# A two-layer graph kernel with contiguous input blocks, x loaded ahead of the adjacency, squares of y of six groups on ScalarE, and a new order of the work

**Profiler page.** One profiled execution on the slowest core, in us unless ns is written; L12 is line 12 of the kernel. 1 busy time (PEld: TensorE's weight loads), 2 busy tenths in 40 slices (PEclk: granted clock), 3 DMA queues, 4 the chain that ended last, 5 costly groups with the idle time before them and its releaser, 6 DMA issues.

```text
span 134.2 us, 3478 instructions; the slowest of 8 cores (129.9 to 134.2 us)
## 1 busy us (share of the span) xinstructions
PE 109.9 (82%) x1062; PEld 90.0 (67%) x1062; DVE 115.6 (86%) x353; ACT 89.5 (67%) x191; POOL 39.0 (29%) x42
## 2 busy tenths in 40 slices
PE   0143979899399999999893998999999929999990
PEld 0122343476389998999692996989999514778980
DVE  0757699997999899999999699999999947879953
ACT  2115179999489999999899378967988145335100
POOL 4051474653163311000007660070000990500000
PEclk9999999999869999999999599999999995999999
DMA  3788999992393096890022008100000000000002
GB/s 85 179 245 241 327 349 297 339 359 107 77 272 125 19 269 217 220 295 8 0 76 88 2 6 189 46 0 5 0 0 7 0 0 0 5 0 0 5 0 81
DMA packets 10966, 15.23 MB, mean 114 GB/s; under 512 B 579, under 2 KB 8900, under 8 KB 9924
## 3 DMA queue, kind: packets, MB, share of 16 engines
q1 hardware_dynamic: 10512, 14.62, 36.1%
q10 hardware_dynamic: 436, 0.39, 0.8%
HBM read 14.75 MB, written 0.26 MB: 112 GB/s over the span
## 4 chain that ended last, share of the span: by engine, by line
PE 36%; DVE 21%; issue 17%; DMA 8%; ACT 8%; POOL 4%; SPq 1%; DVEq 1%; ACTq 0%; POOLq 0%
DMA rows<-x_keys 8%; PE S L375 5%; PE S L377 5%; PE S L376 5%; PE O L410 5%; PE O L412 5%; PE O L414 5%; DVE wts_lo L722 4%; POOL key_scale L903 4%; PE O L405 3%; ACT wts L510 3%; DVE squares L647 3%; DVE wts L715 2%; DVE squares_y L685 2%; DVE rows L615 2%
## 5 line engine op out<-in xcount | busy, mean ns | idle before, releaser
L715 DVE TENSOR_TENSOR wts<-adj,wts 128x1024 f32<-128x1024 f32 x32 | 38.8, 1217 | 4.1 <-ACT wts L517 4.0
L410 PE MATMUL O<-vals,wts 128*128 128x129 f16 x176 | 32.3, 227 | 2.3 <-DVE wts_lo L722 2.3
L517 ACT ACTIVATE wts<-S,key_scale 128x256 f32<-128x256 f32 (+1 forms) x52 | 23.1, 538 | 14.4 <-PE O L414 7.1
L412 PE MATMUL O<-vals,wts 128*128 128x128 f16 x176 | 32.2, 224 | 0.0
L414 PE MATMUL O<-vals,wts_lo 128*128 128x129 f16 x176 | 32.1, 225 | 0.0
L375 PE MATMUL S<-q_T,keys 128*128 128x256 f16 (+1 forms) x92 | 27.4, 298 | 3.0 <-ACT wts L517 2.9
L377 PE MATMUL S<-q_T,keys 128*128 128x256 f16 (+1 forms) x92 | 27.4, 298 | 0.0
L376 PE MATMUL S<-q_T,keys 128*128 128x256 f16 (+1 forms) x92 | 27.4, 298 | 0.0
L722 DVE TENSOR_TENSOR wts_lo<-wts 128x1024 f16<-128x1024 f32 x22 | 26.5, 1218 | 0.0
L903 POOL TENSOR_TENSOR key_scale<-sq_len,neg_half 128x4 f32<-128x4 f32 x8 | 14.4, 1803 | 40.7 <-DVE sq_len L692 40.7
L510 ACT ACTIVATE wts<-S,key_scale 128x256 f32<-128x256 f32 (+1 forms) x52 | 23.3, 532 | 0.6 <-PE S L377 0.6
(11 more groups left out here) (84 smaller groups left out, 139.1 us busy)
## 6 DMA issues: line engine op xcount, KB each, us to landing
adj<-adjT SPq DMA_DIRECT2D x8, 1024.0 KB, 14.1
rows<-y_keys SPq DMA_DIRECT2D x8, 256.0 KB, 3.9
y_T<-yT SPq DMA_DIRECT2D x8, 256.0 KB, 4.2
rows<-x_keys SPq DMA_DIRECT2D x7, 256.0 KB, 11.4
out<-x_res ACTq DMA_DIRECT2D x2, 128.0 KB, 1.7
x_res<-x_own SPq DMA_DIRECT2D x1, 128.0 KB, 2.6
x_res<-x_own ACTq DMA_DIRECT2D x1, 128.0 KB, 2.8
w_T<-WT SPq DMA_DIRECT2D x1, 64.0 KB, 11.5
```

The costliest lines, as they stand in the source:

```text
L410: nc.tensor.matmul(o, hi[:, c], v[:, 0, 0:D + 1], start=first and j == 0 and u % HALF == 0, stop=False, skip_group_check=True)
L412: nc.tensor.matmul(o[:, 0:D], hi[:, c], v[:, 1, 0:D], start=False, stop=False, skip_group_check=True)
L517: last = nc.scalar.activation(e[:, c], S[i % 2][:, c], ACT.Exp, scale=key_scale[1][:, t0 + j:t0 + j + 1])
L715: nc.vector.tensor_tensor(w, adj[:, t0:t0 + n, u0 * P:(u0 + un) * P], w, ALU.mult).then_inc(wts_ready, 1)
```

**Timings so far.**

| | before |
|---|---|
| time, median of 3 | 135.11 us (134.77 to 136.22) |
| profiled execution, its time / span of its slowest core | 135.7 us / 134.2 us |
| spans of the 8 cores | 129.9 to 134.2 us |
| PE busy | 109.9 us (82%) |
| VectorE busy | 115.6 us (86%) |
| ScalarE busy | 89.5 us (67%) |
| GpSimd busy | 39.0 us (29%) |
| chain that ended last | PE 36%, DVE 21%, issue 17%, DMA 8%, ACT 8%, POOL 4% |

**Task.**

```python
h = relu(layernorm(x))                                  # 4096 x 128
A = exp(8 * tanh((h @ h.T) / (|h| |h|.T) * b / 8)) * adj
x = x + (A / A.sum(-1) @ h) @ W.T + bias
h = relu(layernorm(x))
P = softmax(l2norm(h) @ l2norm(y).T + (1 - adj) * -1e10)
x = x + 0.5 * (P @ y) + 0.5 * h
```

**Modification.** The host lays x, y, y transposed and the adjacency out in blocks, so that each transfer of a group reads one contiguous block of DRAM. SyncE's list gets a table of its own: all seven x groups are issued first, then the adjacency blocks, with the y groups and y transposed after or between them. The sum of squares of y is on ScalarE for groups 2 to 7 (before: 4, 5 and 6) and on VectorE for groups 0 and 1. The beats of nearly all work change. The diff also adds options that are not used at these settings: WARM_FIRST and WARM_SECOND are 0 and the warm list is empty, F32_KEYS and F32_VALUES name the same three groups as F32_GROUPS = 3 did, and square_x on ScalarE is None throughout; one small memset on VectorE (idle) is new.

```diff
 TENSOR_AT = dict(
-    turn_keys=[None, 4, 4, 33, 46, 54, 69, 72],
-    turn_att=[107, 136],
-    project=[110, 143],
-    turn_q1=[124, 161],
-    products=[35, 44, 52, 59, 71, 76, 93, 93, 96, 96, 100, 117, 120, 120, 126, 131, 159, 163, 180, 184, 194,
-        200, 219, 231, 237, 240, 256, 257, 286, 286, 287, 287],
+    warm=[],
+    turn_keys=[None, 4, 6, 29, 47, 49, 67, 67],
+    turn_att=[104, 138],
+    project=[111, 143],
+    turn_q1=[124, 164],
...
 SCALAR_AT = dict(
-    rectify_x=[None, None, -1, None, None, None, None, None],
-    split_x=[None, None, None, 7, 35, 39, 49, 59],
-    copy_q0=[-52],
-    split_q0=[-10],
-    copy_keys=[None, 7, 11, 24, 41, 54, 61, 68],
-    exps=[7, 23, 23, 29, 36, 45, 52, 57, 64, 77, 82, 94, 99, 110, 112, 122, None, None, None, None, None, None,
-        None, None, None, None, None, None, None, None, None, None],
-    split_yT=[72, 97, 123, 123, 126, 133, 153, 178],
-    split_yv=[72, 101, 115, 126, 126, 162, 210, 213],
-    square_y=[None, None, None, None, 142, 180, 198, None],
-    copy_att=[100, 128],
-    copy_att_T=[102, 135],
-    split_q1=[123, 155],
-    values_0=[-59],
+    square_x=[None, None, None, None, None, None, None, None],
+    rectify_x=[None, None, -24, None, None, None, None, None],
+    split_x=[None, None, None, 1, 36, 38, 42, 49],
+    copy_q0=[-57],
+    split_q0=[-27],
+    copy_keys=[None, -17, -1, 23, 43, 43, 58, 68],
+    exps=[12, 16, 29, 39, 40, 50, 52, 58, 71, 75, 82, 93, 102, 110, 118, 120, None, None, None, None, None,
+        None, None, None, None, None, None, None, None, None, None, None],
+    split_yT=[72, 92, 106, 121, 126, 127, 131, 148],
+    split_yv=[112, 124, 139, 156, 177, 178, 178, 300],
+    square_y=[None, None, 99, 120, 127, 136, 164, 201],
...
 VECTOR_AT = dict(
...
-    low_q0=[-21],
-    stats_x=[None, -58, -58, -45, -18, 5, 18, 36],
-    mean_x=[None, -57, -57, -38, -12, 7, 24, 39],
-    var_x=[-60, -51, -45, -30, -2, 10, 29, 42],
-    norm_x=[None, -36, -30, -21, 1, 17, 37, 50],
-    square_x=[None, -25, -21, -2, 6, 25, 39, 58],
-    low_x=[None, None, None, -3, 24, 31, 43, 52],
-    sum_y=[58, 70, 81, 88, None, None, None, 204],
-    max_y=[111, 111, 120, 123, 132, 197, 197, 222],
+    low_q0=[-34],
+    stats_x=[None, -70, -70, -64, -56, -56, -24, -1],
+    mean_x=[None, -69, -69, -62, -43, -40, -17, 2],
+    var_x=[-70, -68, -67, -59, -32, 5, 5, 11],
+    norm_x=[None, -64, -64, -45, 6, 9, 13, 27],
+    square_x=[None, -60, -34, -14, 10, 17, 27, 40],
+    low_x=[None, None, None, -18, 10, 12, 35, 35],
+    sum_y=[35, 66, None, None, None, None, None, None],
+    max_y=[58, 101, 101, 120, 130, 132, 156, 221],
-    make_q0=[-57],
+    make_q0=[-67],
...
 POOL_AT = dict(
-    rstd_x=[-46, -45, -45, -22, 26, 78, 80, 98],
-    inv_x=[-59, -5, 11, 28, 34, 90, 122, 147],
-    inv_y=[158, 174, 176, 228, 246, 261, 287, 287],
-    rstd_1=[212, 279],
-    len_1=[169, 231],
+    rstd_x=[-59, -38, -35, -22, 32, 70, 86, 165],
+    inv_x=[-63, 7, 50, 96, 111, 189, 197, 204],
+    inv_y=[222, 222, 238, 266, 266, 297, 297, 300],
+    rstd_1=[230, 271],
+    len_1=[221, 270],
+)
+
+DMA_AT = dict(
+    x=[None, -55, -18, -11, -11, 5, 16, 44],
+    adj=[45, 45, 85, 88, 92, 98, 101, 175],
+    w=[-14],
+    y=[99, 146, 153, 199, 204, 214, 214, 218],
+    yT=[72, 181, 262, 262, 262, 283, 287, 287],
 )
...
             def load_x(g):
-                sp.dma_start(rows[:, group(g), 0:D], x_keys[:, group(g), :]).then_inc(x_in[g], 16)
+                sp.dma_start(rows[:, group(g), 0:D], x_keys[g]).then_inc(x_in[g], 16)
 
             def load_adj(g):
-                sp.dma_start(adj[:, group(g), :], adjT[:, group(g), :]).then_inc(adj_in[g], 16)
-
-            sp.dma_start(x_res[:, 0:GT // 2, :], x_own[:, 0:GT // 2, :]).then_inc(x_in[0], 16)
-            load_x(1)
-            load_x(2)
-            load_adj(0)
-            load_x(3)
-            load_adj(1)
-            for g in range(4, NG):
-                load_x(g)
-                load_adj(g - 2)
-            sp.dma_start(w_T[:, :], WT).then_inc(w_in, 16)
-            for g in range(NG):
-                if g < NF:
+                sp.dma_start(adj[:, group(g), :], adjT[g]).then_inc(adj_in[g], 16)
+
+            def load_w():
+                sp.dma_start(w_T[:, :], WT).then_inc(w_in, 16)
+
+            def load_y(g):
+
+                if fp32_values(g):
                     sp.wait_ge(products_done, last_with[g] + 1)
                 else:
                     sp.wait_ge(*split_low(g))
                 sp.wait_ge(x_ss, g + 1)
-                sp.dma_start(rows[:, group(g), 0:D], y_keys[:, group(g), :]).then_inc(y_in[g], 16)
+                sp.dma_start(rows[:, group(g), 0:D], y_keys[g]).then_inc(y_in[g], 16)
+
+            def load_yT(g):
                 if g >= YSLOTS:
                     sp.wait_ge(yT_lo, g - YSLOTS + 1)
-                sp.dma_start(y_T[:, g % YSLOTS, :], yT[:, cols(g)]).then_inc(yT_in[g], 16)
-                if g < 2:
-                    load_adj(NG - 2 + g)
+                sp.dma_start(y_T[:, g % YSLOTS, :], yT[g]).then_inc(yT_in[g], 16)
+
+            sp.dma_start(x_res[:, 0:GT // 2, :], x_own[:, 0:GT // 2, :]).then_inc(x_in[0], 16)
+            for beat in BEATS:
+                for g in due(DMA_AT["x"], beat):
+                    load_x(g)
+                for g in due(DMA_AT["adj"], beat):
+                    load_adj(g)
+                for _ in due(DMA_AT["w"], beat):
+                    load_w()
+                for g in due(DMA_AT["y"], beat):
+                    load_y(g)
+                for g in due(DMA_AT["yT"], beat):
+                    load_yT(g)
...
-    two_layers(nc, dram("x_keys", [P, N // P, D]), dram("x_own", [P, Q // P, D]), dram("y_keys", [P, N // P, D]),
-               dram("yT", [D, N]), dram("adjT", [P, N // P, Q]), dram("WT", [D, D]), dram("bias", [D]), dram("b", [1]),
+    G, T = N // Q, Q // P
+    two_layers(nc, dram("x_keys", [G, P, T, D]), dram("x_own", [P, T, D]), dram("y_keys", [G, P, T, D]),
+               dram("yT", [G, D, Q]), dram("adjT", [G, P, T, Q]), dram("WT", [D, D]), dram("bias", [D]), dram("b", [1]),
                dram("out", [P, Q // P, D], "ExternalOutput"))
...
     tiles = lambda a: np.ascontiguousarray(a.reshape(-1, P, a.shape[1]).transpose(1, 0, 2))
+    groups = lambda a: np.ascontiguousarray(a.reshape(-1, Q // P, P, a.shape[1]).transpose(0, 2, 1, 3))
...
-        maps.append({"x_keys": tiles(xc), "x_own": tiles(xc[:Q]), "y_keys": tiles(yc),
-                     "yT": np.ascontiguousarray(yc.T), "adjT": tiles(adj[c * Q:(c + 1) * Q][:, order].T),
+        maps.append({"x_keys": groups(xc), "x_own": tiles(xc[:Q]), "y_keys": groups(yc),
+                     "yT": np.ascontiguousarray(yc.reshape(-1, Q, D).transpose(0, 2, 1)),
+                     "adjT": groups(adj[c * Q:(c + 1) * Q][:, order].T),
```

More of the change, by code:

```diff
@@ L36 @@
 SPLIT_FROM = (12, 20)
-F32_GROUPS = 3
 F32_STEPS = (16, 17, 20, 31)
-TENSOR_AT = dict(
-    turn_keys=[None, 4, 4, 33, 46, 54, 69, 72],
-    turn_att=[107, 136],
-    project=[110, 143],
-    turn_q1=[124, 161],
-    products=[35, 44, 52, 59, 71, 76, 93, 93, 96, 96, 100, 117, 120, 120, 126, 131, 159, 163, 180, 184, 194,
-        200, 219, 231, 237, 240, 256, 257, 286, 286, 287, 287],
+F32_KEYS = (0, 1, 2)
+F32_VALUES = (0, 1, 2)
+WARM = 4
+WARM_FIRST = 0
+WARM_SECOND = 0
+TENSOR_AT = dict(
+    warm=[],
[3 more added lines that the diff above has]
+    turn_q1=[124, 164],
+    products=[32, 44, 50, 54, 67, 67, 84, 84, 101, 101, 102, 122, 123, 123, 126, 135, 153, 167, 182, 185, 207,
+        215, 219, 219, 237, 242, 261, 269, 282, 291, 297, 300],
@@ L68 @@
+    split_yT=[72, 92, 106, 121, 126, 127, 131, 148],
+    split_yv=[112, 124, 139, 156, 177, 178, 178, 300],
+    square_y=[None, None, 99, 120, 127, 136, 164, 201],
+    copy_att=[99, 130],
+    copy_att_T=[103, 135],
+    split_q1=[125, 157],
+    values_0=[-35],
 )
 VECTOR_AT = dict(
-    low_yT=[73, 102, 123, 127, 129, 130, 166, 187],
-    low_yv=[92, 123, 123, 123, 146, 201, 227, 244],
-    low_q0=[-21],
-    stats_x=[None, -58, -58, -45, -18, 5, 18, 36],
-    mean_x=[None, -57, -57, -38, -12, 7, 24, 39],
@@ L85 @@
-    sum_1=[95, 128],
-    residual=[98, 129],
-    stats_1=[100, 130],
-    mean_1=[102, 130],
[L89 to L96, removed]
-    make_q0=[-57],
+    low_keys=[None, None, None, None, None, None, None, None],
+    low_yT=[88, 95, 109, 126, 126, 126, 128, 182],
+    low_yv=[125, 125, 148, 158, 169, 197, 217, 247],
+    low_q0=[-34],
@@ new lines @@
+    stats_x=[None, -70, -70, -64, -56, -56, -24, -1],
[4 more added lines that the diff above has]
+    low_x=[None, None, None, -18, 10, 12, 35, 35],
+    scale_x=[-62, -44, -13, 21, 33, 33, 53, 62],
+    sum_y=[35, 66, None, None, None, None, None, None],
+    max_y=[58, 101, 101, 120, 130, 132, 156, 221],
+    low=[None, None, None, None, None, None, 58, 59, 75, 77, 87, 91, 97, 111, 112, 123, None, None, 153, 165,
```

(126 more changed lines are left out.)

3 lines of the change are left out of this document (removed).

**Outcome.** The edit saved 6.1% of the run time.

The kernel after took 126.97 us (median of 4, 126.39 to 128.10) against 135.17 us before: ratio 0.939, 95% interval 0.931 to 0.948. The forecast was 129.6 us with a range of 126.5 to 133.0.

A forecast was written before the change was run, and what follows sets the result against it. The prediction took VectorE to bound the kernel through most of its length. From 135.1 us it took 3 (start), 1.5 (squares) and 1.5 (late stall), giving 129.1; with 0.5 for new waits, 129.6 us, range 126.5 to 133.0.

The forecast's parts named there:

- Late wait: At 109.16 us: ScalarE's 4.65 us wait for GpSimd's power ends, as groups 5 and 6 are squared earlier; counted 1.5 us.
- Start: Kernel start: with x groups queued first, VectorE's x waits go and first tanh comes at about 15 us; counted 3 us.
- Squares: Squares of y go from five groups on VectorE to two, taking 2.6 us off VectorE; counted 1.5 us.
- The way to the other side: Adjacency blocks 2 to 7 or extra squares hold up ScalarE's tanh mid-kernel: 136.5 us; slower by over 1%: 0.04.
- the 0.5 us taken off for new waits: Half a microsecond allowed for new small waits of the changed order, raising the forecast from 129.1 to 129.6 us.

**Why the prediction held, and where its steps were off.**

**The main causes.** Two parts of the change make 8.0 of the 9.4 us that the whole change gains on one chip. They were put into the kernel before by themselves: issuing all x groups before the adjacency blocks gave 132.5 us for 135.9; taking the squares and maxima of y groups 5 and 6 earlier gave 131.3 us for 135.4; both together gave 127.9 us for 135.9, beside 126.5 us for the whole change.

**Late wait: cause right, size too small.** The forecast said that ScalarE's wait of 4.65 us for GpSimd's power (its inverse root of the squared lengths of y group 5) would end, and counted 1.5 us. Ended alone, it gave 4.1 us. The count was read from a window that cut the stall in two: from 100 to 110 us TensorE idles 1.9 us, but from 105 to 115 it idles 2.9 us, and there its granted clock is 0.83 on average instead of 1.00, after the idle time, on all eight cores; part of the stretch is at 1.2 GHz instead of 2.4. By an estimate from that mean, 10 x 0.17 = 1.7 us of full-speed work is lost at most, as the slow stretch may have begun while TensorE still idled. Together that is up to 4.6 us, near the 4.1 measured. With the wait gone TensorE is busy 10.00 of these 10 us at 1.00.

**What makes that wait.** The forecast named late squares and a power of 5.00 us, and did not ask why this power took five times as long as the shortest ones (1.0 us). Both were needed here. With the squares early the power still took 4.73 us, but nobody waited for it in the late stretch. And the power had run while VectorE went through 3.9 us of TENSOR_TENSOR instructions back to back; it ended 1.1 us after they did. With VectorE's squares of y group 7 (0.85 us) put between the late maxima and the next such instruction, and nothing else changed, the power took 1.01 us and ScalarE's wait for it was gone; but then the power of group 7 took 6.99 us instead of 1.85 and made ScalarE wait 4.77 us, so the time stayed at 135.1 us. In the new order, squares just as late cost no wait, with VectorE idle 0.84 us there. And in the kernel after a power takes 16.75 us and costs nothing, as it ends 0.71 us before the exp that reads it. The Trainium skill, GPSIMD Engine Reference, Specifications, says that GpSimd's SBUF interfaces are shared with VectorE, with contention against VectorE instructions with two SBUF inputs; the trace agrees, by these durations. The Trainium skill, SBUF — State Buffer, "SBUF: two separate sides", describes the shared pair as held by one side for a whole instruction; that alone does not give the 16.75 us, in which VectorE went through sixteen such instructions one after another, while other powers (1.47 and 1.85 us) were let in between two of them. What decides which of the two happens stays open.

**Start: the size right in part by luck, the path wrong for this kernel.** The forecast counted 3 us for early x, by way of a first tanh at about 15 us. With the load order alone in the old lists, the tanh of the slowest core starts at 15.71 us for 19.22 and the kernel gains 3.4 us. But the forecast read a slow core: over the eight cores the first tanh stood at 18.0 us in the median, and from step 17 on the median core gains only 1.5 us of it. In the kernel after the tanh starts at 18.98 us on the slowest core, since the new list of ScalarE puts the copies of the keys of groups 1 and 2 ahead of it, and in steps 0 to 6 the kernel is up to 3.6 us later than before. It then goes from 1.5 us behind at step 6 to 1.5 us ahead at step 15. That the early x is what it gains by there, spent on preparation of later groups, is read from the lists and not shown by a run. That the new lists depend on early x is shown: with the loads interleaved again the kernel took 131.6 us, 4.7 us more.

**Squares: of the size counted, but not clear of the noise.** The forecast counted 1.5 us for three groups of squares off VectorE. Put back there, they cost 1 to 2 us (ratio to before 0.952, 0.942 to 0.963, for 0.939, 0.931 to 0.948), of which a part may be new waits for GpSimd (3.3 us on one core, 1.1 on another, none on the rest).

**What was missed.** The layout was not counted at all. With the old layout the kernel took 130.8 us (ratio to before 0.960, 0.952 to 0.968, for 0.939). ScalarE then waits up to 3.3 us for y transposed near step 10 (up to 1.6 with contiguous blocks), on one core VectorE waits as long for the last adjacency block, and TensorE's granted clock falls on four cores right after (0.66 to 0.86 from 60 to 70 us). In the old list of loads the old layout shows nothing of this: the kernel before with the two parts keeps it, has no such wait and takes 127.9 us. Why some cores wait longer than others wasn't settled, nor were the last 1.4 us between the two parts and the whole.

**The way to the other side.** The forecast feared that adjacency blocks 2 to 7 stand behind a y transfer that waits. Blocks 2 to 5 stand only behind a part of y transposed that waits for nothing, and all were issued by 11.7 us on core 7. Blocks 6 and 7 wait behind y groups, at 32.50 and 45.69 us; but they did so in the kernel before too, where six blocks stood between the x groups and not eight (32.33 and 41.66 us). On four cores VectorE waits 0.9 to 1.4 us for the adjacency. Nothing of the size feared came.

**Why the sum held.** Two terms were too small, the late wait by 2.6 us and the layout, which was put at nothing; against them stand the 0.5 us taken off for new waits, the new waits of the changed lists themselves, and a start that came by another path than forecast. These errors were not foreseen to cancel, and the terms as measured one by one (3.4, 4.1, 1 to 2 and, for the layout, 3.8 us) come to more than the 8.2 us gained. That the time came out only 2.6 us under the forecast, inside the range near its lower end, is in part luck.

**What to carry to other kernels.**

When a GpSimd operation stands in a chain that others wait for, do not plan with its shortest duration while VectorE is busy without a gap: ask for it well before it is needed, or put other VectorE work behind the request, and after each move look at all later GpSimd operations again, as the wait can come back at the next one. Size a stall with a window around all of it and with TensorE's granted clock after it, since the slow stretch behind can be worth as much as half the idle time. And when loads are put in another order, judge it at fixed points of the work and on all cores over several executions, not by when the first step of one core starts.

**What the runs showed of the hardware that was not expected.**

- A 128x4 power on GpSimd takes 1.0 us by itself, and in four cases here 4.73, 5.00, 6.99 and 16.75 us while VectorE issues TENSOR_TENSOR instructions on SBUF back to back. These four ended 0.8 to 1.1 us after the last such instruction ahead of a break. The 5.00 us were the same on all eight cores (4.99 to 5.00) and so were the 16.75; but when the kernel after ran again, it was 14.47 us on one core, with no gap in VectorE's run where the power was let in.
- A gap of 0.2 us is break enough. VectorE in the kernel after, where the 16.75 us end at 107.57:
```profile
105.48 1.22 DVE L805 TENSOR_TENSOR wts_lo<-wts 128x1024 f16<-128x1024 f32 x1
106.92 1.23 DVE L798 TENSOR_TENSOR wts<-adj,wts 128x1024 f32<-128x1024 f32 x1 [0.22 <-ACT wts L592]
```
- A break is not always needed. In the same kernel the power begun at 110.11 us took 1.85 us, beside these:
```profile
109.87 1.22 DVE L798 TENSOR_TENSOR wts<-adj,wts 128x1024 f32<-128x1024 f32 x1
111.01 1.22 DVE L805 TENSOR_TENSOR wts_lo<-wts 128x1024 f16<-128x1024 f32 x1
```
- VectorE's squares let the power through: it took 1.01 us beside four of them. Each is a SCALAR_TENSOR_TENSOR with a DVE_READ_ACCUMULATOR behind it; which of the two makes the break wasn't tested.
- The same bytes in the same number of packets (10512 on the main queue) kept ScalarE waiting up to 3.3 us from strided DRAM and up to 1.6 us from contiguous blocks, both in the second burst of loads.
